# GpSimd clips the shortest group's score rows and multiplies the finished sums with the inverse denominators

**Trace summary.** One profiled execution on the slowest core, in us unless ns is written; L12 is line 12 of the kernel. 1 busy time (PEld: TensorE's weight loads), 2 busy tenths in 40 slices (PEclk: granted clock), 3 DMA queues, 4 the chain that ended last, 5 costly groups with the idle time before them and its releaser, 6 DMA issues. The chain is left out here.

```text
span 3817.9 us, 122938 instructions
## 1 busy us (share of the span) xinstructions
PE 3611.7 (95%) x51200; PEld 2270.9 (59%) x51200; DVE 2769.0 (73%) x5593; ACT 1655.8 (43%) x3138; POOL 846.5 (22%) x1486
## 2 busy tenths in 40 slices
PE   7999999999999999989999999999999999999998
PEld 4555555555555555556666666666666666666666
DVE  4444444444444443279999999999999999999996
ACT  3222222222222222136666655665565555655655
POOL 1333333333333333311111111111111111111110
PEclk9999999999999999989999999999999999999999
DMA  3111100111011000232222222223222223222221
GB/s 104 34 33 33 33 32 29 33 33 33 27 33 33 27 25 28 64 94 66 68 67 69 69 69 80 77 77 91 65 80 75 78 74 90 62 79 80 80 77 39
DMA packets 111304, 223.33 MB, mean 58 GB/s; under 512 B 8160, under 2 KB 85472, under 8 KB 102624
## 3 DMA queue, kind: packets, MB, share of 16 engines
q1 hardware_dynamic: 110816, 216.19, 19.3%
HBM read 165.70 MB, written 50.47 MB: 57 GB/s over the span
## 5 line engine op out<-in xcount | busy, mean ns | idle before, releaser
L807 ACT ACTIVATE probs<-ps_attn 128x512 f32<-128x512 f32 x2176 | 1182.1, 595 | 808.1 <-PE ps_attn L955 806.0
L973 PE MATMUL ps_attn<-probs,vx 128*32 128x128 f32 x17408 | 831.6, 277 | 15.3 <-issue 11.1
L955 PE MATMUL ps_attn<-ident,rows 64*128 64x64 f32 x17408 | 785.5, 230 | 29.0 <-issue 14.7
L878 DVE TENSOR_SCALAR rows<-rows,row_max 128x1664 f32<-128x1664 f32 (+15 forms) x1024 | 801.3, 783 | 0.0
L955 PEld LDWEIGHTS ps_attn<-ident,rows 64*128 64x128 f32 x17408 | 639.9, 139 | 257.0 <-issue 138.9
L800 POOL TENSOR_SCALAR_AFFINE_SELECT rows<-rows 128x128 f32<-128x128 f32 x1024 | 302.2, 295 | 1809.3 <-DVE rows L878 1809.3
L441 DVE TENSOR_TENSOR act<-ps,silu_w 128x512 f32<-128x512 f32 x256 | 175.2, 689 | 641.2 <-POOL silu_w L238 641.2
L973 PEld LDWEIGHTS ps_attn<-probs,vx 128*32 128x32 f32 x17408 | 460.1, 110 | 226.2 <-issue 21.6
L238 POOL TENSOR_TENSOR silu_w<-silu,weightT 128x512 f32<-128x512 f32 x256 | 339.2, 1325 | 1066.1 <-ACT silu L312 1065.3
L869 DVE CUSTOM_DVE_ANT_0 rows<-ps_attn,early 128x640 f32<-128x640 f32 (+7 forms) x512 | 452.0, 883 | 29.4 <-PE ps_attn L932 29.1
L869 DVE CUSTOM_DVE_ANT_0 rows<-ps_attn,factor 128x640 f32<-128x640 f32 (+7 forms) x512 | 452.2, 883 | 16.7 <-PE ps_attn L932 16.4
(11 more groups left out here) (105 smaller groups left out, 2952.6 us busy)
## 6 DMA issues: line engine op xcount, KB each, us to landing
early<-table SPq DMA_DIRECT2D x32, 1024.0 KB, 19.3
factor<-table SPq DMA_DIRECT2D x32, 1024.0 KB, 19.1
q_parts<-early SPq DMA_DIRECT2D x96, 128.0 KB
k_parts<-early SPq DMA_DIRECT2D x96, 128.0 KB
early<-q_parts SPq DMA_DIRECT2D x32, 384.0 KB
early<-k_parts SPq DMA_DIRECT2D x64, 192.0 KB
qx<-q_parts SPq DMA_DIRECT2D x32, 384.0 KB
kx<-k_parts SPq DMA_DIRECT2D x64, 192.0 KB
```

The source lines that it names most:

```text
L807: nc.scalar.activation(dst, src, func, scale=scale).then_inc(t_read, 1)
L878: nc.vector.tensor_scalar(row, row, 0.0, top[:, s % NTOP:s % NTOP + 1], ALU.max, ALU.subtract).then_inc(row_done, 1)
L955: last[h] = nc.tensor.transpose(bank_of("half", (j, h))[:, at:at + HALF], rows[q][own, r, k * P:(k + 1) * P], ident[own, own])
L973: last = mm(ps[a * QW:(a + 1) * QW, ACC, q * P:(q + 1) * P].rearrange("p (h c) -> p h c", h=2), vx[u % 2][:, k, :], probs_of(c, a), start= ...
```

**Timings so far.**

| what | value |
|---|---|
| time, median of 3 runs (lowest, highest) | 3822.94 us (3821.85, 3824.82) |
| the profiled execution: time, span | 3819.74 us, 3817.9 us |
| busy over the span | PE 3611.7 us (95%), DVE 2769.0 us (73%), ACT 1655.8 us (43%), POOL 846.5 us (22%) |
| busy in the stretch 2400 to 2600 us, within the attention | PE 185.68, DVE 195.02, ACT 120.04, POOL 30.08 us of 200 |
| granted TensorE clock in that stretch | 1.00 of full speed |
| GpSimd's multiplication of 128x512 by 128x512 f32 in the first stage (L238) | 1325 ns, 256 times |

**Reference program.**

```python
q, k, val = proj(Wq), proj(Wk), proj(Wv)
R_hat = (1.0 + exp(vv)) / (1.0 + exp(vv - wv * R))     # R = |i - j|, one w and v for each head
scores = relu(einsum('bhqd,bhkd->bhqk', q, k)) * R_hat[None]
scores = where(causal, -inf, scores)
attn = softmax(scores / sqrt(hd), axis=-1)
ctx = einsum('bhqk,bhkd->bhqd', attn, val)
return ctx @ Wo + bo
```

**Change tried.** For group 0, VectorE's `less_max` falls away; GpSimd does the same operation in six pieces of 128 or 256 columns a head, placed among its masks of groups 0 and 2, and signals each with a semaphore of its own, `clipped`. The multiplication of the sums with the inverse denominators goes from VectorE to GpSimd, two heads later, behind the first mask of the head. GpSimd's list of work is written out by head in place of the loop over tiles, and the waits on `row_done` and `diag_done` count anew. The pace of the slots reckons no second pass for group 0's tiles.

```diff
--- before.py
+++ after.py
@@ -612,7 +612,7 @@
         factor_in = [unit0.factor_in, sem("factor_in1")]
         vx_done = sem("vx_done")
         s_psum, scaled = sem("s_psum"), sem("s_scaled")
-        row_done, diag_done = sem("row_done"), sem("diag_done")
+        row_done, diag_done, clipped = sem("row_done"), sem("diag_done"), sem("clipped")
         t_psum, t_read = sem("t_psum"), sem("t_read")
         pv_done, o_done = sem("pv_done"), sem("o_done")
         inv_done, normed = sem("inv_done"), sem("normed")
@@ -638,6 +638,11 @@
         first_slot = [next(s for s, x in enumerate(slots) if tiles[x[0]][0] == u) for u in range(NU)]
         last_slot = first_slot[1:] + [NS]
         last_slot = [s - 1 for s in last_slot]
+        CLIPS = 6
+        pool_clips = {n for n, (u, q, r) in enumerate(tiles) if q == 0}
+        row_done_at = {n: i + 1 for i, n in enumerate(n for n in range(len(tiles)) if n not in pool_clips)}
+        masked_at = {n: QT * u + {0: 11, 1: 16, 2: 12, 3: 4}[q] for n, (u, q, r) in enumerate(tiles) if r == QUAD - 1}
+        slot_of = {n: s for s, (n, k0, kn) in enumerate(slots)}
         first_chunk = [next(c for c, x in enumerate(chunks) if x[0] == u) for u in range(NU)]
         last_chunk = [c - 1 for c in first_chunk[1:] + [NC]]
         chunk_at = {(u, *block): c for c, (u, half, blocks) in enumerate(chunks) for block in blocks}
@@ -645,7 +650,7 @@
         ends_tile = lambda s: s + 1 == NS or slots[s + 1][0] != slots[s][0]
         pace = [0]
         for s, (n, k0, kn) in enumerate(slots):
-            second = SECOND_WORK + (k0 + kn) // 2 if ends_tile(s) else 0
+            second = SECOND_WORK + (k0 + kn) // 2 if ends_tile(s) and n not in pool_clips else 0
             pace.append(pace[-1] + SLOT_WORK + kn + second)
 
         def row_free(s):
@@ -787,18 +792,59 @@
             for i in range(2):
                 nc.gpsimd.memset(vx[i][:, :, HD:HD + 1], 1.0).then_inc(consts, 1)
             pool.wait_ge(consts, 2)
-            for n, (u, q, r) in enumerate(tiles):
-                b, h, t = u // H, u % H, QUAD * q + r
-                if n % QT == 0:
-                    if h == 0:
-                        pool.wait_ge(v_in[b % 2], 16 * (b // 2 + 1))
-                    if u >= 2:
-                        pool.wait_ge(pv_done, last_chunk[u - 2] + 1)
-                    nc.gpsimd.tensor_copy(vx[u % 2][:, :, 0:HD], v_ctx[b % 2][:, :, h * HD:(h + 1) * HD]).then_inc(vx_done, 1)
+
+            def clip(u, r, k0, kn):
+                s = slot_of[tile_at[u, 0, r]]
+                row = rows[0][:, r, k0:k0 + kn]
+                pool.wait_ge(scaled, s + 1)
+                nc.gpsimd.tensor_scalar(row, row, 0.0, top[:, s % NTOP:s % NTOP + 1], ALU.max, ALU.subtract).then_inc(clipped, 1)
+
+            def mask(u, q, r, clips=None):
+                t = QUAD * q + r
                 diag = rows[q][:, r, t * P:(t + 1) * P]
-                pool.wait_ge(row_done, n + 1)
+                if q == 0:
+                    pool.wait_ge(clipped, CLIPS * u + clips)
+                else:
+                    pool.wait_ge(row_done, row_done_at[tile_at[u, q, r]])
                 nc.gpsimd.affine_select(out=diag, in_=diag, compare_op=ALU.is_ge, fill=MASKED, base=0,
                                         pattern=[[-1, P]], channel_multiplier=1).then_inc(diag_done, 1)
+
+            def normalise(u):
+                b, h = u // H, u % H
+                pool.wait_ge(inv_done, u + 1)
+                nc.gpsimd.tensor_tensor(v_ctx[b % 2][:, :, h * HD:(h + 1) * HD], o_t[u % 2][:, :, 0:HD],
+                                        inv[:, u % 2, :].unsqueeze(2).to_broadcast([P, QT, HD]), ALU.mult).then_inc(normed, 1)
+
+            for u in range(NU):
+                b, h = u // H, u % H
+                if h == 0:
+                    pool.wait_ge(v_in[b % 2], 16 * (b // 2 + 1))
+                if u >= 2:
+                    pool.wait_ge(pv_done, last_chunk[u - 2] + 1)
+                nc.gpsimd.tensor_copy(vx[u % 2][:, :, 0:HD], v_ctx[b % 2][:, :, h * HD:(h + 1) * HD]).then_inc(vx_done, 1)
+                mask(u, 3, 0)
+                if u >= 2:
+                    normalise(u - 2)
+                for r in range(1, QUAD):
+                    mask(u, 3, r)
+                clip(u, 0, 0, P)
+                mask(u, 0, 0, 1)
+                clip(u, 1, 0, 2 * P)
+                mask(u, 0, 1, 2)
+                clip(u, 2, 0, P)
+                mask(u, 2, 0)
+                clip(u, 2, P, 2 * P)
+                mask(u, 0, 2, 4)
+                mask(u, 2, 1)
+                clip(u, 3, 0, 2 * P)
+                mask(u, 2, 2)
+                clip(u, 3, 2 * P, 2 * P)
+                mask(u, 0, 3, 6)
+                mask(u, 2, 3)
+                for r in range(QUAD):
+                    mask(u, 1, r)
+            for u in range(NU - 2, NU):
+                normalise(u)
 
         @block.scalar
         def _(act_e):
@@ -873,6 +919,8 @@
             def less_max(s):
                 n, k0, kn = slots[s]
                 u, q, r = tiles[n]
+                if n in pool_clips:
+                    return
                 row = rows[q][:, r, 0:k0 + kn]
                 dve.wait_ge(scaled, s + 1)
                 nc.vector.tensor_scalar(row, row, 0.0, top[:, s % NTOP:s % NTOP + 1], ALU.max, ALU.subtract).then_inc(row_done, 1)
@@ -880,12 +928,6 @@
             def invert(u):
                 dve.wait_ge(t_read, read_count["fold", u])
                 nc.vector.reciprocal(inv[:, u % 2, :], o_t[u % 2][:, :, HD]).then_inc(inv_done, 1)
-
-            def normalise(u):
-                b, h = u // H, u % H
-                dve.wait_ge(inv_done, u + 1)
-                nc.vector.tensor_tensor(v_ctx[b % 2][:, :, h * HD:(h + 1) * HD], o_t[u % 2][:, :, 0:HD],
-                                        inv[:, u % 2, :].unsqueeze(2).to_broadcast([P, QT, HD]), ALU.mult).then_inc(normed, 1)
 
             def add(b, g, half):
                 n = b * GB + g
@@ -899,8 +941,6 @@
                 for u in norm_before.get(s, ()):
                     invert(u)
                 scale(s)
-                for u in norm_before.get(s, ()):
-                    normalise(u)
                 if s and ends_tile(s - 1):
                     less_max(s - 1)
                 for k in add_after.get(s, ()):
@@ -936,10 +975,12 @@
                 u, half, blocks = chunks[c]
                 for q in sorted({q for q, r, k in blocks}):
                     n = tile_at[u, q, QUAD - 1]
-                    if blocks[0][2] == 0:
-                        pe.wait_ge(row_done, n + 1)
+                    if blocks[0][2] == 0 and n in pool_clips:
+                        pe.wait_ge(clipped, CLIPS * (u + 1))
+                    elif blocks[0][2] == 0:
+                        pe.wait_ge(row_done, row_done_at[n])
                     if blocks[-1][2] >= QUAD * q:
-                        pe.wait_ge(diag_done, n + 1)
+                        pe.wait_ge(diag_done, masked_at[n])
 
             def transposed(j):
                 for c in (2 * j, 2 * j + 1):
```

**Outcome.** The kernel now needs 1.1% more time.

The kernel became slower: 3864.49 us median (3862.42 to 3866.95) against 3823.05 us, a ratio of 1.0108 with a 95% interval of 1.0091 to 1.0126. Some 41 us were lost where 75 had been forecast as gained.

A forecast was written before the change was run, and what follows sets the result against it. VectorE, the tighter engine, would lose 125 us of work, but TensorE's 112 us of waits capped the gain; a third off left about 75, so 3,823 less 75 is 3,748 us, 3,710 to 3,795 in eight cases of ten.

The forecast's parts named there:

- VectorE is the tighter one: From about 1,690 us to the end, VectorE has work for 195.0 of 200 us, TensorE for 185.7.
- That is 1.95 us a head, 125 us over 64 heads: VectorE's stream per head: four clips, 1.53 us together, and one multiplication of 0.42 us go away.
- TensorE can give back no more than its 112 us of waits: TensorE's score matmuls idle 59.0 and 53.0 us for VectorE's row maxima; this caps the gain.
- a third taken off: Cut from the 112 us because both engines would be full and score banks only two deep; leaves about 75 us.
- four small score tiles with nothing between them: In the shortest group VectorE asks for these; TensorE must slip them between transposes and outputs; a reason for the third off.
- hold each other up in SBUF: GpSimd's clips against VectorE's long-row clips: at 2.5 us lost a head, about 3,858 us; slower in all 0.07.
- About 4 us in a head: GpSimd's new clips and products, at 2.6 ns an element, in a head of some 33 us.

**Why the prediction was wrong.**

The prediction was 3,748 us, 75 less; measured were 3864.49, 41 more. The main cause is the order in which TensorE issues the score slots. The change also takes group 0's second pass out of the pace by which the slots are laid between transposes and outputs. In each head this puts the first slot of the longest tile, and the shortest tile's slot, one output later; VectorE, with less to do, stands idle there for scores. The kernel before with that pace alone, and nothing moved to GpSimd, took 3888.22 us beside 3826.28. The change with the pace of before, all its work on GpSimd, took 3807.21 us ("the old pace" below). So the new order costs about 60 us either way, and the moved work by itself gains 19.

- **"VectorE is the tighter one."** Right for the kernel before (195.0 of 200 us busy). It did not stay so: in the same stretch after the change VectorE was busy 181.33 us and TensorE 181.92, down from 185.68. Neither is full; each waits for the other in turn.
- **"That is 1.95 us a head, 125 us over 64 heads" off VectorE's work.** Too large. Busy time fell by 77.5 us. The sum took whole durations, and those of neighbours overlap: before, a clip of 128 columns took 0.28 us, but the next instruction began 0.20 us after it, one of 512 columns 0.48 and 0.40, the multiplication 0.42 and 0.34. Five such overlaps of 0.08 us a head are 26 us of the 125, an estimate. Most of the rest is of the same kind: where VectorE now waits, its instructions no longer overlap. From 1700 us on, 2,524 pairs of neighbours overlapped before and 1,941 after (reads of the row maximum left out), 41 us less of overlap in all. Another 2 us are those reads, some of which used to lie under a clip.
- **"TensorE can give back no more than its 112 us of waits", and a third taken off.** This is the step that failed. It took the order of the slots as given, though the diff changes the pace that makes it, and no term stood for that. TensorE's waits for VectorE came out at 112 us again, and VectorE's waits ahead of its score slots rose from 43 to 151 us. Moving the long tile's slot back by one output gave 24 us, moving the short tile's 19.
- **The same term was over-sized even with the order kept.** It took two thirds of all 112 us, as if the removed work stood ahead of all of them. Sorted by the VectorE work just ahead of each wait, 83.5 of the 112 us before stood behind the clips of the rows of 2048, 1664 and 1920 columns (42.4, 28.3 and 12.8 us), which stay on VectorE. Only 28.3 us stood behind work that leaves: 17.2 where the multiplication came just before, 11.1 behind the clip of 512 columns. With the old pace these 28.3 us were gone and the three others were still 40.9, 26.9 and 11.6 us, 81 us of waits in all; VectorE's own waits rose from 43 to 101 us. The change with the old pace shows both waits in one head:

```profile
2750.69 1.29 DVE L926 TENSOR_SCALAR rows<-rows,row_max 128x2048 f32<-128x2048 f32 x1
...
2752.38 0.40 PE L971 MATMUL ps_attn<-kx,qx 128*32 128x512 bf16 x4 [0.98 <-DVE row_max L915]
...
2752.93 0.71 PE L996 MATMUL ps_attn<-ident,rows 64*128 64x64 f32 x16
...
2753.58 0.46 PE L971 MATMUL ps_attn<-kx,qx 128*32 128x512 bf16 x8
...
2754.08 0.39 PE L971 MATMUL ps_attn<-kx,qx 128*32 128x512 bf16 x4
2754.19 0.82 DVE L915 CUSTOM_DVE_ANT_0 rows<-ps_attn,factor 128x640 f32<-128x640 f32 x1 [0.66 <-PE ps_attn L971]
```

  TensorE waits 0.98 us for a free score buffer, as it did before the change at the same place:

```profile
2751.39 0.40 PE L932 MATMUL ps_attn<-kx,qx 128*32 128x512 bf16 x4 [0.98 <-DVE row_max L869]
```

  With the short clips gone VectorE is through its slots sooner, and waits 0.66 us for TensorE, which has transposes to do first. Time saved in the short group is turned into a wait at the end of it. The prediction half saw this (its "four small score tiles with nothing between them"), but took off only a third for it.
- **GpSimd's and VectorE's clips "hold each other up in SBUF", the named way to end slower.** The direction came out, the mechanism did not. With GpSimd's clips cut to one column, so that group 0's rows are neither clipped nor lessened, the kernel took 3867.7 us, as with full clips. VectorE's 2048-column clip took 1282 ns before and after, its multiplications with the factor 884 and 885 ns. TensorE's transposes waited 0.3 us for GpSimd's masks from 1700 us on, and as much with the old pace.
- **"About 4 us in a head" for GpSimd's new work.** Also wrong, and harmless: 2 x 715 + 4 x 1142 + 621 ns is 6.6 us a head, in an engine that idles more than half of the time.
- **The clock**, of which the prediction said nothing, is not the main cause. The granted TensorE clock was 0.991 over the execution before and 0.987 after, and TensorE was busy 3611.7 and 3628.8 us with the same matmuls, so that up to some 17 us of the loss may go with the clock, an estimate. With the old pace the clock was 0.988 and TensorE busy 3621.6 us, so that by the same estimate some 7 of the 57 us that came back may. Why the clock differs stays open. TensorE's busy share tells little: 95% before, 94% after, 95% with the old pace. The Trainium skill says in "Trainium Kernel Development and Optimization", Performance Expectations, that matmul busy time is a bad metric for how close a kernel is to roofline. Here VectorE's waits told the runs apart.

**What to carry to other kernels.**

Where one engine's program fixes the order of work for another, a change of the cost table behind that order is a change of its own: print both orders and price each slot that moves, before the moved work is priced. After moving work off a full engine, fit the order anew; here one number of the lead, 0.68 to 0.70, turned a loss of 41 us into a gain of 29 over the kernel before, whose own lead was not fitted anew. And a wait is given back only if the work that is removed lies ahead of it: ask for each wait which instruction ends it. Here that left 28 of 112 us.

**What the runs showed of the hardware.**

GpSimd's clip by a column of maxima is dear: 287 ns for one column, 715 for 128, 1142 for 256, so about 0.28 us and 3.35 ns for each further column, where VectorE took 282 and 349 ns for 128 and 256. The multiplication of 256 columns took 621 ns on GpSimd and 421 on VectorE.

A mask on GpSimd, 0.29 us alone, took 0.91 us when VectorE's clip ran beside it. Two timelines of the kernel after, first GpSimd's and then VectorE's:

```profile
2724.69 0.91 POOL L809 TENSOR_SCALAR_AFFINE_SELECT rows<-rows 128x128 f32<-128x128 f32 x1
```

```profile
2724.57 0.88 DVE L926 TENSOR_SCALAR rows<-rows,row_max 128x1280 f32<-128x1280 f32 x1
```

The mask ended 0.15 us after the clip did. In the kernel after, 66 masks began while a VectorE clip ran, and each ended 0.15 us after that clip; in the kernel before there were two. The mean of all masks rose from 295 to 334 ns. The Trainium skill, "GPSIMD Engine Reference", Specifications, says that GpSimd's SBUF interfaces are shared with VectorE and contended by its instructions in a 2-port mode or with two SBUF inputs. The trace agrees that the two contend; which mode VectorE's clips ran in, no row tells. On VectorE's side no clip became longer in the kernel after. With the old pace five clips of 1536 columns took some 1.14 us where the others took 1.02, each with a mask that began 0.03 us behind its start.
